# Fourth block's attention: the last batch element in two halves of 256 tokens, and a new order of work on three engines

## The chip, the cores and the metric

The kernel runs on one core of a Trainium2 chip. That core has a matrix engine (PE in the profile, with its weight loads shown as PEld), VectorE (DVE), ScalarE (ACT), GpSimd (POOL) and a queue engine that issues transfers (SP). The engines run on their own and meet only at semaphores. The metric is the device time of one execution in microseconds (us). The kernel before took 2858.22 us, the median of three runs (2849.8 to 2859.19).

## The reference

Four attention blocks run one after the other on four batch elements of 512 tokens with 512 features. The change is in the attention of the fourth block only. It has 16 heads of 32 features and 64 context rows for each element, and it ends with a residual; the MLP that follows is another stage.

```python
x = layer_norm(hidden_states, ln1_w, ln1_b)
q = (x @ q_w + q_b).reshape(B, LQ, H, HD).transpose(0, 2, 1, 3)
k = (encoder_hidden_states @ k_w + k_b).reshape(B, LK, H, HD).transpose(0, 2, 1, 3)
v = (encoder_hidden_states @ v_w + v_b).reshape(B, LK, H, HD).transpose(0, 2, 1, 3)
scores = jnp.einsum('bhqd,bhkd->bhqk', q, k) * scale
scores = jnp.where(mask, scores, mask_value)
attn = jax.nn.softmax(scores, axis=-1)
out = jnp.einsum('bhqk,bhkd->bhqd', attn, v)
out = out.transpose(0, 2, 1, 3).reshape(B, LQ, D)
out = out @ cproj_w + cproj_b
hidden = out + residual
```

Here B is 4, LQ is 512, LK is 64, D is 512, H is 16 and HD is 32.

## The kernel before, in words

Every stage is a function that gives each engine its own instruction list, written out by hand, and a stage ends with a barrier of all engines. The stage of this change is `l3_attention` (L1620). In the profile its tiles are called `l_score`, `l_work` and so on, because the number in a name is left out. The order of the lists is the only schedule there is: an engine that waits for a semaphore holds up everything behind it in its list.

The four elements follow each other; the work of element b+1's normalisation and queries and of element b-1's output is laid between the softmax work of element b. For one element of four token tiles (128 tokens each) the steps are:

- `scale_rows` (L1958, DVE): subtract the mean and divide by the deviation, four tiles. It signals `rows_ready`, on which PE's `turn_norm` and POOL's adding of the output bias to x wait.
- `turn_norm` (PE, four banks), `take_norm` (L1871, ACT, two passes over a bank) and `lows` (L1983, DVE): the transposed, scaled rows as a high and a low part.
- `query` (PE, four banks): twelve matmuls each, three products for each of four slices. `take_query` (L1880, ACT) adds the bias and frees the bank.
- `logits` (PE, one token tile at a time), `shift` (L2003, DVE: add the mask, take the maximum, subtract it), `exps` (L1885, ACT) and `normalise` (L2020, DVE: sum, reciprocal, multiply).
- `turn` (L1766, PE: probabilities of two heads are transposed for all four tiles), `take_turn` (L1889, ACT), `mix` (L1775, PE: probabilities by values, two heads' pairs a bank), `take_mixed` (L1893, ACT: the high part) and `split_mixed` (L2028, DVE: the low part, which frees the bank).
- `out_tile` (L1797, PE: twelve matmuls for one token tile) and `add_out` (L2034, DVE: into x, which frees the bank).

Two PSUM banks (`work`) serve keys, values, queries, mixes and output tiles in turn, two more (`turned`) all transposes, and two `score` tiles the logits. `l3_uses` (L1596) numbers the uses of `work` and `turned` in PE's order. PE waits at each use until the one two before it in the same pair has been freed, so the numbering also decides which engine PE waits for. `roots` (L1867, ACT) takes the square root for the deviations; elements 1 to 3 have theirs before the first `take_query`.

After the loop over elements the last one still has its turning, mixing and output: four groups of two turns and a mix for all 512 tokens, and then four output tiles with nothing else to do.

Of the kernel before, what the change touches and what calls it, by code (L numbers as in the profile page):

```python
# [28 lines left out]
P = 128  # L29
B = 4  # L30
# [1565 lines left out]
def l3_uses():  # L1596
# [3 lines left out]
    for b in range(B):  # L1600
        if b == 0:
            work += [("value", 0), ("value", 1)]
        if b:
            turned += [("turn", b - 1, pair) for pair in range(H // 2)]
            work += [("mix", b - 1, m) for m in range(KT)]
            work += [("out", b - 1, t) for t in range(TPB - 1)]
# [5 lines left out]
        if b + 1 < B:  # L1612
            work += [("query", b + 1, 2), ("query", b + 1, 3)]
    turned += [("turn", B - 1, pair) for pair in range(H // 2)]
    work += [("mix", B - 1, m) for m in range(KT)]
    work += [("out", B - 1, t) for t in range(TPB)]
# [3 lines left out]
def l3_attention(n):  # L1620
# [5 lines left out]
    with ExitStack() as mem:  # L1626
# [37 lines left out]
        def turned_uses(use):  # L1664

            return TURNED[use] // 2 + 1

# [32 lines left out]
        def _(pe):  # L1700
# [65 lines left out]
            def turn(b, pair):  # L1766
# [8 lines left out]
            def mix(b, m):  # L1775
                for pair in (2 * m, 2 * m + 1):
                    use = ("turn", b, pair)
                    pe.wait_ge(turned_free[TURNED[use] % 2], turned_uses(use))
                out = work_bank(("mix", b, m))
                for half in range(2):  # L1780
                    last = pe.matmul(out[2 * HD * half:2 * HD * (half + 1), :], values[:, b, 2 * m + half, :], probs_T[:, 2 * m + half, :],
                                     start=True, stop=True)
                last.then_inc(s["work_done"], 1)

            def turn_and_mix(b):
# [3 lines left out]
                turn(b, 0)  # L1789
                turn(b, 1)  # L1790
                for m in range(GROUPS):
                    if m + 1 < GROUPS:
                        turn(b, 2 * m + 2)
                        turn(b, 2 * m + 3)
                    mix(b, m)

            def out_tile(b, t):  # L1797
                if t == 0:
                    use = ("mix", b, GROUPS - 1)
# [21 lines left out]
            for b in range(B):  # L1821
# [3 lines left out]
                else:  # L1825
                    project_values(0)
                logits(b, 2)
                if b:
                    out_tile(b - 1, 0)
# [3 lines left out]
                if b:  # L1833
                    out_tile(b - 1, 1)
                else:
                    project_values(1)
                if more:
                    turn_norm(b + 1, 2)
                    turn_norm(b + 1, 3)
                logits(b, 3)  # L1840
                if b:
                    out_tile(b - 1, 2)
                if more:
                    query(b + 1, 0)
                    query(b + 1, 1)
                if b:
                    out_tile(b - 1, 3)
                if more:
                    query(b + 1, 2)
                    query(b + 1, 3)  # L1850
                    logits(b + 1, 0)
                    logits(b + 1, 1)
            turn_and_mix(B - 1)
            for t in range(TPB):
                out_tile(B - 1, t)

        @block.scalar
        def _(act):
# [30 lines left out]
            def take_turn(b, pair):  # L1889
                use = ("turn", b, pair)  # L1890
                act.copy(probs_T[:, pair, :], turned_ready(use)).then_inc(turned_free[TURNED[use] % 2], 1)

            def take_mixed(b, m):  # L1893
                act.copy(mixed_hi[:, m, :], work_ready(("mix", b, m))).then_inc(s["mixed_high"], 1)
# [5 lines left out]
            for k in range(KT):  # L1900
                take_norm(0, k)
            for b in range(1, B):
                roots(b)
            for m in range(GROUPS):
                take_query(0, m)
            for b in range(B):
                more = b + 1 < B
                if b:
                    take_turn(b - 1, 0)
                    take_turn(b - 1, 1)  # L1910
                    take_turn(b - 1, 2)
                    take_turn(b - 1, 3)
                    take_mixed(b - 1, 0)
                exps(b, 0)
                if b:
# [5 lines left out]
                    take_mixed(b - 1, 2)  # L1921
                exps(b, 1)
                if b:
                    take_mixed(b - 1, 3)
# [8 lines left out]
            take_turn(B - 1, 0)  # L1933
            take_turn(B - 1, 1)
            for m in range(GROUPS):
                if m + 1 < GROUPS:
                    take_turn(B - 1, 2 * m + 2)
                    take_turn(B - 1, 2 * m + 3)
                take_mixed(B - 1, m)

        @block.vector
        def _(dve):
# [60 lines left out]
            def shift(b, t):  # L2003
# [3 lines left out]
                if t == 0 and b >= 2:  # L2007
                    dve.wait_ge(s["turned_done"], TURNED["turn", b - 2, PAIRS - 1] + 1)
# [19 lines left out]
            def split_mixed(b, m):  # L2028
                use = ("mix", b, m)
                dve.wait_ge(s["mixed_high"], b * GROUPS + m + 1)  # L2030
                dve.tensor_tensor(mixed_lo[:, m, :], work[:, WORK[use] % 2, :], mixed_hi[:, m, :].bitcast(F32), ALU.subtract)\
# [24 lines left out]
            for b in range(B):  # L2056
                more = b + 1 < B
                shift(b, 0)
                if b:
                    split_mixed(b - 1, 0)  # L2060
                shift(b, 1)
                if b:
                    split_mixed(b - 1, 1)
                normalise(b, 0)
                if b:
                    split_mixed(b - 1, 2)
                    split_mixed(b - 1, 3)
# [427 lines left out]
```

## Time and profile before

| | us |
|---|---|
| median of three runs | 2858.22 |
| the profiled execution | 2859.5 |
| its span, first to last instruction | 2857.7 |
| this stage, first DVE instruction to the end of its last `add_out` | 2250.82 to 2475.34 |
| DVE starts the first `shift` of elements 0, 1, 2, 3 | 2292.60, 2330.86, 2376.19, 2420.66 |

The whole kernel keeps PE busy for 94% of the span, DVE for 51%, ACT for 27% and POOL for 13%. In this stage that share says little: in one element's 44.47 us PE is busy for 40.19 us and DVE for 32.38 us, and either waits for the other in turn. The profile's chain of waits starts at the barrier before the last MLP and so says nothing of this stage; it is read from the timelines of its engines, in which a number in brackets is the time that the engine sat idle ahead of an instruction and the instruction that ended it.

### The profile page before, as it was taken

How to read it: one execution, taken by the hardware profiler on the slowest of the kernel's cores; microseconds unless marked ns; L12 is line 12 of the kernel's file. 1: busy time of each engine (PE TensorE's matmuls, PEld its weight loads, DVE VectorE, ACT ScalarE, POOL GpSimd, SP SyncE). 2: the span in 40 equal slices, each digit the busy share in tenths (PEclk: the TensorE clock that was granted, in tenths of full speed). 3: DMA queues.
4: the chain of work that ended last, by engine and by line, in shares of the span. 5: the costliest groups of instructions: out<-in, count | busy, mean ns of one | idle time of the engine just before them, and what ended most of it. 6: DMA issues, size and time to landing. Idle time of an engine off the chain costs nothing. (4 is left out here: it accounts for less than half of the span.)

```text
span 2857.7 us, 30303 instructions
## 1 busy us (share of the span) xinstructions
PE 2676.1 (94%) x12312; PEld 1941.4 (68%) x12312; DVE 1454.7 (51%) x2274; ACT 785.8 (27%) x1363; POOL 380.6 (13%) x246
## 2 busy tenths in 40 slices
PE   9999999999799999889999999879999789799999
PEld 7778777877688887545444444358888656578887
DVE  6465565555854342235445454374344577764442
ACT  4322343123311111115344353431111143331110
POOL 0000000000120000014343343322000310120000
PEclk9999999999999999989999999889999899999999
DMA  4101110110100002021112121020000100100001
GB/s 186 59 30 45 45 60 30 45 44 1 63 15 15 30 0 102 18 53 48 48 48 62 39 59 50 24 107 30 16 15 1 67 1 0 63 1 30 30 1 59
DMA packets 35236, 117.23 MB, mean 41 GB/s; under 512 B 7957, under 2 KB 8086, under 8 KB 25626
## 3 DMA queue, kind: packets, MB, share of 16 engines
q1 hardware_dynamic: 35098, 115.30, 12.2%
q8 instruction: 98, 1.61, 0.2%
q14 instruction: 40, 0.33, 0.0%
HBM read 81.18 MB, written 7.34 MB: 31 GB/s over the span
## 5 line engine op out<-in xcount | busy, mean ns | idle before, releaser
L1534 DVE TENSOR_REDUCE l_top<-l_slot 128x1 f32<-128x512 f32 x256 | 170.4, 679 | 195.9 <-PE l_slot L1345 195.2
L1484 ACT ACTIVATE l_weighed<-l_across 128x512 f32<-128x512 f32 (+1 forms) x320 | 182.8, 594 | 300.0 <-PE l_across L1367 296.4
L546 PE MATMUL l_wide<-l_key_map,l_norm 128*128 128x260 f32 x1024 | 235.3, 383 | 2.7 <-ACT l_norm L701 2.3
L546 PEld LDWEIGHTS l_wide<-l_key_map,l_norm 128*128 128x128 f32 x1024 | 191.8, 190 | 32.1 <-ACT l_norm L701 2.7
L1215 POOL TENSOR_TENSOR l_paired<-l_weighed 128x2048 f32<-128x2048 f32 x32 | 145.5, 4547 | 400.7 <-ACT l_weighed L1484 340.8
L1367 PE MATMUL l_across<-l_q_stack,l_k_stack 99*128 99x512 f32 (+1 forms) x320 | 187.0, 589 | 12.5 <-ACT l_weighed L1484 9.5
L882 DVE TENSOR_TENSOR x<-l_added,x 128x512 f32<-128x512 f32 x128 | 87.0, 687 | 82.1 <-PE l_added L131 60.6
L1345 PE MATMUL l_slot<-l_k_stack,l_q_stack 97*128 97x512 f32 x256 | 113.4, 443 | 16.3 <-DMA l_k_stack<-l_k_parts 8.2
L1367 PEld LDWEIGHTS l_across<-l_q_stack,l_k_stack 99*128 99x128 f32 (+1 forms) x320 | 59.6, 188 | 97.2 <-issue 61.6
L129 PE MATMUL l_added<-l_value_map_hi,l_probs_T_hi 128*128 128x512 f32 x256 | 112.8, 441 | 6.7 <-DVE x L882 2.4
L2269 ACT ACTIVATE l2m_hidden<-l2m_up,columns 128x512 f32<-128x512 f32 x64 | 44.1, 690 | 272.5 <-PE l2m_up L131 262.6
L2269 ACT ACTIVATE l3m_hidden<-l3m_up,columns 128x512 f32<-128x512 f32 x64 | 44.1, 690 | 272.5 <-PE l3m_up L131 261.3
L2269 ACT ACTIVATE l0m_hidden<-l0m_up,columns 128x512 f32<-128x512 f32 x64 | 44.2, 692 | 271.2 <-PE l0m_up L131 258.9
L129 PE MATMUL l3m_up<-l3m_norm_hi,l3m_w1h 128*128 128x512 f32 x256 | 101.2, 395 | 2.4 <-DVE l3m_norm_lo L2334 1.4
L129 PE MATMUL l0m_up<-l0m_norm_hi,l0m_w1h 128*128 128x512 f32 x256 | 100.6, 393 | 2.4 <-DVE l0m_norm_lo L2334 1.4
L130 PE MATMUL l_added<-l_value_map_lo,l_probs_T_hi 128*128 128x512 f32 x256 | 102.2, 399 | 0.0
L131 PE MATMUL l_added<-l_value_map_hi,l_probs_T_lo 128*128 128x512 f32 x256 | 102.0, 398 | 0.0
L129 PE MATMUL l2m_up<-l2m_norm_hi,l2m_w1h 128*128 128x512 f32 x256 | 100.8, 394 | 0.6 <-DVE l2m_norm_lo L2334 0.4
L130 PE MATMUL l3m_up<-l3m_norm_lo,l3m_w1h 128*128 128x512 f32 x256 | 100.4, 392 | 0.0
L131 PE MATMUL l3m_up<-l3m_norm_hi,l3m_w1l 128*128 128x512 f32 x256 | 100.3, 392 | 0.0
L130 PE MATMUL l2m_up<-l2m_norm_lo,l2m_w1h 128*128 128x512 f32 x256 | 100.0, 391 | 0.0
L130 PE MATMUL l0m_up<-l0m_norm_lo,l0m_w1h 128*128 128x512 f32 x256 | 99.9, 390 | 0.0
(375 smaller groups left out, 5970.0 us busy)
## 6 DMA issues: line engine op xcount, KB each, us to landing
l_k_stack<-l_k_parts SPq DMA_DIRECT2D x192, 72.0 KB, 2.0
l_q_stack<-l_q_parts SPq DMA_DIRECT2D x192, 64.0 KB, 2.0
l_wk<-in_weights SPq DMA_DIRECT2D x9, 1024.0 KB, 4.8
l_wv<-in_weights SPq DMA_DIRECT2D x9, 1024.0 KB, 4.8
l_wo<-in_weights SPq DMA_DIRECT2D x9, 1024.0 KB, 4.8
l_wqT<-in_weights SPq DMA_DIRECT2D x8, 1024.0 KB, 7.0
l0m_raw<-in_weights SPq DMA_DIRECT2D x8, 1024.0 KB, 4.7
l2m_raw<-in_weights SPq DMA_DIRECT2D x8, 1024.0 KB, 4.7
```

What stands on the lines that cost most here:

```text
L129: pe.matmul(out, lh, rh, start=start, stop=False)
L130: pe.matmul(out, lh, rl, start=False, stop=False)
L131: return pe.matmul(out, ll, rh, start=False, stop=stop)
L546: last = pe.matmul(wide[:, j, 0:W], norm[:, k, at:at + P], key_map[:, k, b, :, :].rearrange("p h c -> p (h c)"), start=k == 0, stop=k == K ...
L882: dve.tensor_tensor(n.x[:, t, :], added[:, t % 2, :], n.x[:, t, :], ALU.add).then_inc(s["out_added"], 1)
L1215: pool.tensor_tensor(paired[:, :, :], weighed[:, first % RING, :, :], weighed[:, (first + 1) % RING, :, :], ALU.add)\
L1345: pe.matmul(slot[:, i % 2, :], q_stack[0:ROW + 1, g % 2, j, t * P:(t + 1) * P], k_stack[0:ROW + 1, g % 2, j, 0:S], start=True, stop=True). ...
L1367: pe.matmul(across[0:height(c), use % 2, :], k_stack[0:LAST, g % 2, j, keys_of(c)], q_stack[0:LAST, g % 2, j, :], start=True, stop=True).t ...
L1484: act.activation(weighed[0:height(c), (CHUNKS * g + c) % RING, j, :], across[0:height(c), use % 2, :], ACT.Exp)\
L1534: dve.tensor_reduce(top[:, t, j:j + 1], slot[:, i % 2, :], AX.X, ALU.max, negate=True).then_inc(s["top_ready"], 1)
L2269: act.activation(hidden[:, i % 2, :], up[:, m, :], activation, bias=n.col(bias, f * KT + m))\
```

## The change

The instructions and the arithmetic are the same but for the last element, whose turns, mixes, their copies and splits are done for tokens 0 to 255 first, then their two output tiles, then the same for tokens 256 to 511. Each of those instructions there is half as wide and there are twice as many, except the transposes, of which there are as many as before. Everything else is order:

- ACT takes the four queries of element 0 ahead of the roots of elements 1 to 3.
- In elements 1 and 2, ACT finishes all turns and mixes of the element before ahead of its first exponential; DVE splits mixes 0 and 1 between the first two shifts, and 2 and 3 behind the second.
- `lows` moves up: two behind the first `normalise`, two behind the first `add_out` (in element 0 all four lie around the first `normalise`). ACT scales two banks ahead of the third exponential and two behind it.
- PE projects output tile 3 of the element before behind all four queries, not between them, and turns the normalised rows ahead of the first two output tiles. In element 0 two turns of rows come ahead of the values.
- In element 3, ACT takes the first half's first turns and mix ahead of the last exponential, and DVE splits the first half's mixes ahead of the last `normalise`.

```diff
     for b in range(B):
-        if b == 0:
+        if b:
+            turned += [("turn", b - 1, pair, 0) for pair in range(H // 2)]
+            work += [("mix", b - 1, m, 0) for m in range(KT)]
+            work += [("out", b - 1, t) for t in range(TPB - 1)]
+        else:
             work += [("value", 0), ("value", 1)]
...
         if b + 1 < B:
             turned += [("norm", b + 1, k) for k in range(KT)]
-            work += [("query", b + 1, 0), ("query", b + 1, 1)]
+            work += [("query", b + 1, m) for m in range(KT)]
...
+    for half in range(2):
+        turned += [("turn", B - 1, pair, half) for pair in range(H // 2)]
+        work += [("mix", B - 1, m, half) for m in range(KT)]
+        work += [("out", B - 1, t) for t in (2 * half, 2 * half + 1)]
...
+        def tiles_of(b, half):
+
+            return range(TPB) if b + 1 < B else range(2 * half, 2 * half + 2)
+
+        def tokens_of(b, half):
+
+            tiles = tiles_of(b, half)
+            return slice(tiles[0] * P, (tiles[-1] + 1) * P)
...
-                    pe.wait_ge(s["probs_ready"], (b + 1) * TPB)
-                out = turned_bank(("turn", b, pair))
-                for t in range(TPB):
+                    pe.wait_ge(s["probs_ready"], b * TPB + tiles_of(b, half)[-1] + 1)
+                out = turned_bank(("turn", b, pair, half))
+                for t in tiles_of(b, half):
...
+                for side in range(2):
+                    last = pe.matmul(out[2 * HD * side:2 * HD * (side + 1), tokens], values[:, b, 2 * m + side, :],
+                                     probs_T[:, 2 * m + side, tokens], start=True, stop=True)
...
-                else:
-                    project_values(0)
-                logits(b, 2)
-                if b:
-                    out_tile(b - 1, 0)
+                    logits(b, 2)
                 if more:
                     turn_norm(b + 1, 0)
                     turn_norm(b + 1, 1)
                 if b:
-                    out_tile(b - 1, 1)
+                    out_tile(b - 1, 0)
                 else:
-                    project_values(1)
+                    project_values(0)
                 if more:
                     turn_norm(b + 1, 2)
                     turn_norm(b + 1, 3)
+                if b:
+                    out_tile(b - 1, 1)
+                else:
+                    logits(b, 2)
+                    project_values(1)
                 logits(b, 3)
                 if b:
                     out_tile(b - 1, 2)
                 if more:
-                    query(b + 1, 0)
-                    query(b + 1, 1)
+                    for m in range(GROUPS):
+                        query(b + 1, m)
                 if b:
                     out_tile(b - 1, 3)
...
-            turn_and_mix(B - 1)
-            for t in range(TPB):
-                out_tile(B - 1, t)
+            for half in range(2):
+                turn_and_mix(B - 1, half)
+                out_tile(B - 1, 2 * half)
+                out_tile(B - 1, 2 * half + 1)
...
+            for m in range(GROUPS):
+                take_query(0, m)
             for b in range(1, B):
                 roots(b)
-            for m in range(GROUPS):
-                take_query(0, m)
...
                 exps(b, 2)
-                if more:
-                    for k in range(KT):
-                        take_norm(b + 1, k)
+                if more and b:
+                    take_norm(b + 1, 2)
+                    take_norm(b + 1, 3)
+                if not more:
+                    for pair in range(4):
+                        take_turn(b, pair, 0)
+                    take_mixed(b, 0, 0)
                 exps(b, 3)
```

ScalarE at the start of the stage, before: `l_deviation` are the roots of elements 1 to 3, `l_queries` the four queries of element 0.

```order
L1878 ACTIVATE l_turned<-l_turned,columns 128x512
L1869 ACTIVATE l_deviation<-l_second 128x4 x3
L1882 ACTIVATE l_queries<-l_work,columns 128x512 x4
L1887 ACT_TABLE_LOAD
L1887 ACTIVATE l_probs<-l_probs 128x1024 x3
```

The same place after:

```order
L1890 ACTIVATE l_turned<-l_turned,columns 128x512
L1894 ACTIVATE l_queries<-l_work,columns 128x512 x4
L1881 ACTIVATE l_deviation<-l_second 128x4 x3
L1899 ACT_TABLE_LOAD
L1899 ACTIVATE l_probs<-l_probs 128x1024 x2
```

The queries no longer stand behind the roots, and two exponentials instead of three stand ahead of the first `take_norm`.

VectorE at the start of element 1, before: three rows are a `shift` (or, with `l_total`, a `normalise`), `l_mixed_lo` is a split of element 0's mixes.

```order
L2013 TENSOR_TENSOR l_probs<-l_score,l_mask 128x1024
L2016 TENSOR_REDUCE l_top<-l_probs 128x16
L2017 TENSOR_TENSOR l_probs<-l_probs,l_top 128x1024
L2031 TENSOR_TENSOR l_mixed_lo<-l_work,l_mixed_hi 128x512
L2013 TENSOR_TENSOR l_probs<-l_score,l_mask 128x1024
L2016 TENSOR_REDUCE l_top<-l_probs 128x16
L2017 TENSOR_TENSOR l_probs<-l_probs,l_top 128x1024
L2031 TENSOR_TENSOR l_mixed_lo<-l_work,l_mixed_hi 128x512
L2023 TENSOR_REDUCE l_total<-l_probs 128x16
L2024 RECIPROCAL l_inverse<-l_total 128x16
L2025 TENSOR_TENSOR l_probs<-l_probs,l_inverse 128x1024
L2031 TENSOR_TENSOR l_mixed_lo<-l_work,l_mixed_hi 128x512 x2
```

The same place after (`l_norm_lo` is `lows` of element 2):

```order
L2037 TENSOR_TENSOR l_probs<-l_score,l_mask 128x1024
L2040 TENSOR_REDUCE l_top<-l_probs 128x16
L2041 TENSOR_TENSOR l_probs<-l_probs,l_top 128x1024
L2055 TENSOR_TENSOR l_mixed_lo<-l_work,l_mixed_hi 128x512 x2
L2037 TENSOR_TENSOR l_probs<-l_score,l_mask 128x1024
L2040 TENSOR_REDUCE l_top<-l_probs 128x16
L2041 TENSOR_TENSOR l_probs<-l_probs,l_top 128x1024
L2055 TENSOR_TENSOR l_mixed_lo<-l_work,l_mixed_hi 128x512 x2
L2047 TENSOR_REDUCE l_total<-l_probs 128x16
L2048 RECIPROCAL l_inverse<-l_total 128x16
L2049 TENSOR_TENSOR l_probs<-l_probs,l_inverse 128x1024
L2010 TENSOR_TENSOR l_norm_lo<-l_turned,l_norm_hi 128x512 x2
```

The second shift now stands behind two splits, and the first two `lows` stand ahead of the third shift.

VectorE at the end of the stage, before (`x<-l_work,x` is an `add_out`):

```order
L2023 TENSOR_REDUCE l_total<-l_probs 128x16
L2024 RECIPROCAL l_inverse<-l_total 128x16
L2025 TENSOR_TENSOR l_probs<-l_probs,l_inverse 128x1024
L2038 TENSOR_TENSOR x<-l_work,x 128x512
L2031 TENSOR_TENSOR l_mixed_lo<-l_work,l_mixed_hi 128x512 x4
L2038 TENSOR_TENSOR x<-l_work,x 128x512 x4
```

The same place after:

```order
L2055 TENSOR_TENSOR l_mixed_lo<-l_work,l_mixed_hi 128x256 x4
L2047 TENSOR_REDUCE l_total<-l_probs 128x16
L2048 RECIPROCAL l_inverse<-l_total 128x16
L2049 TENSOR_TENSOR l_probs<-l_probs,l_inverse 128x1024
L2062 TENSOR_TENSOR x<-l_work,x 128x512 x2
L2055 TENSOR_TENSOR l_mixed_lo<-l_work,l_mixed_hi 128x256 x4
L2062 TENSOR_TENSOR x<-l_work,x 128x512 x2
```

Four half splits stand ahead of the last `normalise`, and the four output adds come in two pairs with the other four half splits between them.

## Rows read from the trace of the kernel before

**Rows 1.** Stretches: length, busy us and instructions by engine, granted clock, DMA share, GB/s.

```profile
2330.86:2376.19 45.33, 40.53 (x194) 29.57 (x193) 35.33 (x42) 18.51 (x28) 6.46 (x5) 1.00 0.00 1
2376.19:2420.66 44.47, 40.19 (x194) 29.63 (x193) 32.38 (x36) 18.51 (x28) 0.00 (x0) 1.00 0.00 1
2420.66:2475.34 54.68, 45.56 (x216) 31.39 (x214) 35.32 (x40) 17.29 (x28) 0.00 (x0) 0.97 0.00 0
2278.90:2285.50 6.60, 2.89 (x7) 2.31 (x8) 4.77 (x14) 1.45 (x4) 1.65 (x2) 0.50 0.00 0
1121.80:1125.20 3.40, 2.79 (x13) 2.80 (x14) 1.89 (x6) 1.19 (x2) 0.00 (x0) 0.50 0.93 349
```

**Rows 2.** Timeline of PE, element 0's queries, logits: start, us, instruction, [idle before, releaser].

```profile
2282.61 0.79 PE L129 MATMUL l_work<-l_norm_hi,l_wq_hi 128*128 128x512 f32 x1 [6.69 <-ACT l_queries L1882]
2285.76 0.40 PE L130 MATMUL l_work<-l_norm_lo,l_wq_hi 128*128 128x512 f32 x1
2290.57 3.72 PE L1762 MATMUL l_score<-l_keys,l_queries 128*128 128x256 f32 x16 [0.78 <-ACT l_queries L1882]
```

**Rows 3.** Timeline of DVE, the rows of element 1 and element 0's first shift.

```profile
2281.86 1.92 DVE L1964 TENSOR_SCALAR l_rows<-x,l_mean_var,l_spread 128x512 f32<-128x512 f32 x4
2292.60 1.22 DVE L2013 TENSOR_TENSOR l_probs<-l_score,l_mask 128x1024 f32<-128x1024 f32 x1 [8.83 <-PE l_score L1762]
```

**Rows 4.** Timeline of DVE in element 2: a split, a shift, an add, a normalise.

```profile
2381.74 0.69 DVE L2031 TENSOR_TENSOR l_mixed_lo<-l_work,l_mixed_hi 128x512 fp32r<-128x512 f32 x1 [1.82 <-ACT l_mixed_hi L1894]
2390.47 1.21 DVE L2013 TENSOR_TENSOR l_probs<-l_score,l_mask 128x1024 f32<-128x1024 f32 x1
2394.12 0.68 DVE L2038 TENSOR_TENSOR x<-l_work,x 128x512 f32<-128x512 f32 x1
2394.72 1.21 DVE L2023 TENSOR_REDUCE l_total<-l_probs 128x16 f32<-128x1024 f32 x1
2397.39 1.28 DVE L1986 TENSOR_TENSOR l_norm_lo<-l_turned,l_norm_hi 128x512 fp32r<-128x512 f32 x2
```

**Rows 5.** Waits, the whole stage: us in total, times, longest.

```profile
DVE l_norm_lo L1986 <- ACT l_turned L1878: 4.4, 6, 1.0
PE l_score L1762 <- ACT l_queries L1882: 3.1, 4, 0.8
```

**Rows 6.** Timeline of ACT in element 2: an exponential, then the first two banks' scaling.

```profile
2394.23 1.06 ACT L1887 ACTIVATE l_probs<-l_probs 128x1024 f32<-128x1024 f32 x1 [5.71 <-DVE l_probs L2017]
2395.20 0.76 ACT L1877 ACTIVATE l_norm_hi<-l_turned,columns 128x512 fp32r<-128x512 f32 x1
2396.52 0.78 ACT L1877 ACTIVATE l_norm_hi<-l_turned,columns 128x512 fp32r<-128x512 f32 x1
```

**Rows 7.** Timelines of DVE, POOL and PE, end of element 1.

```profile
2367.38 2.26 DVE L2025 TENSOR_TENSOR l_probs<-l_probs,l_inverse 128x1024 f32<-128x1024 f32 x1
2366.01 6.02 POOL L1697 TENSOR_TENSOR x<-x,l_bo_row 128x512 f32<-128x512 f32 x4 [34.72 <-DVE l_rows L1964]
2370.30 0.50 PE L129 MATMUL l_work<-l_norm_hi,l_wq_hi 128*128 128x512 f32 x1 [0.57 <-DVE x L2038]
```

**Rows 8.** Timeline of PE at the tail: turns, a group, the first output matmul.

```profile
2452.32 3.30 PE L1771 MATMUL l_turned<-ident,l_probs 128*128 128x128 f32 x16 [4.33 <-DVE l_probs L2025]
2456.97 1.09 PE L1771 MATMUL l_turned<-ident,l_probs 128*128 128x128 f32 x8
2457.99 1.08 PE L1781 MATMUL l_work<-l_probs_T,l_values 128*64 128x512 f32 x4
2463.37 0.50 PE L129 MATMUL l_work<-l_wo_hi,l_mixed_hi 128*128 128x512 f32 x1 [1.41 <-DVE l_mixed_lo L2031]
```

**Rows 9.** Groups by line and shape: busy us, mean ns; then one tile's durations in ns.

```profile
L1891 ACT COPY l_probs_T<-l_turned 128x512 f32<-128x512 f32 x32 | 17.5, 594 | 20.0 <-PE l_turned L1771 19.9
L1055 DVE TENSOR_TENSOR l_soft<-l_score,l_top x4: 424/424/425, 1173.4 to 1200.0; 128x256 f32<-128x256 f32 x4
```

**Rows 10.** Timeline of PE after a wait in the second block's stage.

```profile
1122.41 3.86 PE L260 MATMUL l_turn_turned<-ident,l_turn_rows 128*128 128x128 f32 x21 [3.09 <-DVE l_turn_rows L201]
```

More of the change, by code:

```diff
@@ L1773, in turn, with mix, turn_and_mix @@
                 last.then_inc(s["turned_done"], 1)
-            def mix(b, m):
+            def mix(b, m, half):
                 for pair in (2 * m, 2 * m + 1):
-                    use = ("turn", b, pair)
+                    use = ("turn", b, pair, half)
                     pe.wait_ge(turned_free[TURNED[use] % 2], turned_uses(use))
[L1779 to L1782, printed above, removed]
+                out, tokens = work_bank(("mix", b, m, half)), tokens_of(b, half)
+                for side in range(2):
+                    last = pe.matmul(out[2 * HD * side:2 * HD * (side + 1), tokens], values[:, b, 2 * m + side, :],
+                                     probs_T[:, 2 * m + side, tokens], start=True, stop=True)
                 last.then_inc(s["work_done"], 1)
-            def turn_and_mix(b):
+            def turn_and_mix(b, half=0):
                 if b == 0:
@@ L1887, in exps, with take_turn, take_mixed @@
                 act.activation(probs[:, b % 2, t, :, :], probs[:, b % 2, t, :, :], ACT.Exp, scale=SCALE).then_inc(s["exped"], 1)
[L1889 to L1894, printed above, removed]
+            def take_turn(b, pair, half=0):
+                use, tokens = ("turn", b, pair, half), tokens_of(b, half)
+                act.copy(probs_T[:, pair, tokens], turned_ready(use)[:, tokens]).then_inc(turned_free[TURNED[use] % 2], 1)
+            def take_mixed(b, m, half=0):
+                tokens = tokens_of(b, half)
+                act.copy(mixed_hi[:, m, tokens], work_ready(("mix", b, m, half))[:, tokens]).then_inc(s["mixed_high"], 1)
             roots(0)
@@ L2067, in _ @@
                     split_mixed(b - 1, 3)
+                if b == 0:
+                    lows(b + 1, 0)
+                    lows(b + 1, 1)
+                normalise(b, 0)
+                if b == 0:
+                    lows(b + 1, 2)
+                    lows(b + 1, 3)
+                elif more:
+                    lows(b + 1, 0)
+                    lows(b + 1, 1)
                 shift(b, 2)
@@ L2070, in _ @@
                     add_out(b - 1, 0)
+                    if more:
+                        lows(b + 1, 2)
+                        lows(b + 1, 3)
                 else:
@@ L2073, in _ @@
                 normalise(b, 1)
-                if more:
-                    lows(b + 1, 0)
-                    lows(b + 1, 1)
                 if b:
@@ L2080, in _ @@
                     take_values(1)
-                if more:
-                    lows(b + 1, 2)
-                    lows(b + 1, 3)
                 shift(b, 3)
@@ L2086, in _ @@
                     add_out(b - 1, 2)
+                if not more:
+                    add_out(b - 1, 3)
                 normalise(b, 2)
@@ L2089, in _ @@
                     scale_rows(b + 2)
+                if not more:
+                    for m in range(GROUPS):
+                        split_mixed(b, m, 0)
                 normalise(b, 3)
-                if b:
+                if b and more:
                     add_out(b - 1, 3)
+            add_out(B - 1, 0)
+            add_out(B - 1, 1)
             for m in range(GROUPS):
-                split_mixed(B - 1, m)
-            for t in range(TPB):
-                add_out(B - 1, t)
+                split_mixed(B - 1, m, 1)
+            add_out(B - 1, 2)
+            add_out(B - 1, 3)
 def mlp_stage(n, tag, scale, offset, row, first, second, bias, activation, kind="layer", eps=1e-5, src_dram=None, kept=None, out_dram=None):
```

76 lines of the change are left out of this document (36 added, 40 removed).

## The prediction, made before the changed kernel ran

> **What bounds the kernel now.** The page's chain of waits begins only at the last MLP's barrier, so I read the stage by itself: first a table of stretches from one element's first `shift` to the next one's, then the engines' timelines in them. Elements 1 and 2 take 45.33 and 44.47 us, element 3's first shift to the stage's end 54.68 [rows 1]; element 0 takes 38.26, from its first shift at 2292.60 to 2330.86, where the next stretch begins. In none is an engine busy throughout; the length is a chain that changes engines. In elements 1 and 2 it runs on VectorE from the first shift to the third tile's output add (`add_out` 2), because that add frees the bank for the second query; then on PE through four groups of twelve matmuls (queries 1 to 3 and the last output tile) and the logits; and back to the next first shift. What counts is therefore VectorE's idle time up to that add, and PE's afterwards. Before the first shift PE waits 6.69 us for ScalarE [rows 2], and VectorE 8.83 for PE [rows 3].
>
> I add up changes against the profiled execution (2859.5 us, span 2857.7) and take the sum off the median, 2858.22.
>
> **The start of the stage: -8.2 us.** PE stood 6.69 us because the first query's bank was behind the roots in ScalarE's list, and those wait for VectorE's moments [rows 2]. With the queries first, the wait goes. It also cost clock: from 2278.90 to 2285.50 the granted clock is 0.50, that is 1.2 GHz [rows 1], and the seven matmuls from 2282.61 to 2285.76 took 3.15 us [rows 2]. At full clock twelve take 2.7 us (the four tail groups and the last add end 11.97 us after the first output matmul at 2463.37 [rows 8], at 2475.34 [rows 1]; less 1.1 for the last drain and add, a quarter of it), so seven take 1.6. Gain 6.69 + 1.55 = 8.25, and the first shift is ready for PE at 2284.35. What is late next is VectorE: the rows of element 1, done at 2283.78 [rows 3], now need a root that stands behind the fourth query. That query is taken a tile of logits ahead of the shift, 2.03 us (2290.57 [rows 2] to 2292.60 [rows 3]), at 2282.3; root, reciprocal and rows bring 2284.4. Both meet, so -8.2. Bounds: -8.8, all the idle time [rows 3], and -6.7, without the clock's part.
>
> **Element 0: +2.5.** A shift takes 3.65 us (2390.47 to 2394.12), an add 0.60, a normalise 2.67 [rows 4]; these go on unchanged. But the first two `lows` now follow two shifts directly, with the normalise behind them. ScalarE must first take an exponential (0.97 to the next instruction) and then two passes over a bank (1.32 a bank) [rows 6]. So VectorE waits 0.97 + 1.32 + 0.15 for signals = 2.45, and for the second bank 1.32 - 0.60 = 0.7. Before, waiting for lows was 4.4 us in three elements, 1.5 each [rows 5]. Net +1.65. Next, POOL adds the bias to x as soon as rows are ready, now beside element 0's first shift, where VectorE used to be idle. A two-tensor SBUF instruction beside that work took 2.26 us [rows 7], the shift's passes 1.21 [rows 4]: 0 to +1.0 for the shift's subtraction; I take +0.6, as only one of its three passes is of that kind. The GPSIMD Engine Reference of the Trainium skill (Specifications) says that POOL's path to SBUF is shared with VectorE instructions that have two SBUF inputs; the 2.26 us row agrees, and by that rule the price would be the full +1.0. Last, PE waits about 5 us for the first lows and will turn the next rows and the third tile's logits at 1.2 GHz, 0 to +0.8; I take +0.25, as VectorE still has a normalise and two lows to do. From the fourth shift on the chain is as before.
>
> **Elements 1 and 2: +0.5 and +1.4.** The wait for the first split (1.82 [rows 4]) stays. The second split now follows it and needs two more turns (1.02 from turn to mix), a mix and a copy: about 1.4 of waiting, where a shift used to lie. Lows 2 and 3 stand behind the third shift, but ScalarE's scaling of these banks stands behind that shift's exponential: 0.97 + 1.32 + 0.15, less the add of 0.60 in between, 1.85; then 0.7. Old waiting for lows was 1.5. Together 1.4 + 1.85 + 0.7 - 1.5 = +2.45. On PE the last output tile now lies behind the fourth query, so its copy is hidden and the 0.8 us wait before the logits [rows 5] goes, with 0.2 for the restart: -1.0. Element 2: +1.4. Element 1 was 0.86 longer than element 2 [rows 1]: its fourth query waited for `add_out` 3, which stood behind a multiply of 2.26 us [rows 7]; with output tile 3 last, the query no longer needs that bank: +0.5. Bounds: -1.9 and -1.0 if the new waits of VectorE vanish, +1.4 and +2.4 if PE's part gives nothing.
>
> **The last element and the tail: -3.5.** Before: 31.66 us to the first turn (2452.32), 11.05 to the first output matmul (2463.37) [rows 8], 11.97 to the end; 54.68. The first turns came after a PE wait of 4.33, at half clock: sixteen in 3.30 us where eight take 1.02 to the next mix [rows 8]. Now the first half's turning and mixing runs beside VectorE's second half of softmax. On VectorE up to the third normalise I count four shifts (14.6), waits (1.82 + 1.4), four splits and four adds (4.8), three normalises (8.0): 30.7 us. Then four half splits; 256 columns from PSUM take 0.424 us [rows 9]; the third and fourth wait for mixes whose banks the first two free, with a copy each: +2.6, to 33.3. Two output tiles run then, 5.45, over the last normalise: 38.8. The second half's turns and mixes have half of PE's 2.02 us a group (2456.97 to 2459.0, by the 1.02 to the mix and 1.0 for it [rows 8]), so 4 x 1.05, plus the 1.41 us drain of copy and split [rows 8] and 0.2: 5.9. Then two tiles, 5.45, and the last add, 1.1: 51.2. Copies of half size are not in the trace: between 0.30 and 0.594 us [rows 9]; I take 0.42, as VectorE's. At the upper end the second half's chain is 11.05 less about 1.3 of half clock, 9.7 in place of 5.9, and the tail gives +0.3.
>
> **PE's new gaps: +0.8.** Query 0 of the next element needs the bank that `add_out` 1 frees, and that add now comes just ahead of the fourth shift. By the sums above PE then idles about 3.5 us before query 0 and 1.5 before query 1, in element 0 about 2.7 before query 2. A wait of 3.09 us elsewhere [rows 10] was followed by 0.50 granted over 3.4 us [rows 1]. In such a stretch a busy PE loses 1.7 us, most of it covered by the 1.5 us wait before query 1. Bounds: 0, and 3.3 for each of three gaps (a low stretch of 6.6 us as at 2278.90 [rows 1], all busy), 10. I take 0.8.
>
> Sum: -8.2 + 2.5 + 0.5 + 1.4 - 3.5 + 0.8 = -6.5 us, which is 2853.0 for the profiled execution and 2851.7 for the median.
>
> **Rivals.** About 0.3%, or 8.6 us, is what a measurement of this kernel can tell from no change.
>
> A, faster: the waits for lows and splits are half of what I put down, since ScalarE is seldom more than one copy behind, and the clock stays up: -8.2 + 1.3 - 0.5 + 0.4 - 3.5 = -10.5, 2847.7; with one of these alone, near 2849. For it: in elements 1 and 2 ScalarE is busy for 18.51 us only [rows 1]. Against: the waits are single chains of exponential and scaling, whose lengths are in [rows 6].
>
> B, the halves are no cheaper than wholes (the upper end above): -6.5 + 3.8 = -2.7, 2855.5. For it: a copy is 594 ns [rows 9], with an unknown fixed part. Against: the 0.424 us row.
>
> C, slower: PE's clock. If it falls in the gaps of elements 1 and 2 and stays at 1.2 GHz through query 1 to the logits, each chain of 4 x 2.7 and the 2 us of a logits tile [rows 2, 3] doubles: 2 x 12.8 = +25.6 in place of the +0.8, 2876.5. It decides when the low level lasts so long that over 8.0 us are lost in each of the two elements (half of the 7.3 of gain and the 8.6 to be told). Against: the stretch at 2278.90 lasted 6.6 us and ended while PE worked. The Trainium skill's page TensorE: Matmul & The Clock Gate (HAM oscillation) warns that a matrix engine that waits between short bursts starts each burst at half rate, which speaks against this change; the 0.50 rows agree that a wait can do it. By that rule each of the three gaps has its low stretch of 3.4 us, 3 x 1.7 = 5.1 in place of 0.8, and the time would be 2856.0.
>
> **How the numbers follow.** Forecast 0.40, A 0.36, B 0.17, C 0.07. The forecast's own range is 2850 to 2855. A counts as faster, forecast and B as no change, C as slower: 0.36, 0.57, 0.07. Low end 2846 takes in nearly all of A, high end 2857.5 all of B; what is left out is C and the ends of A.
>
> **What would show it.** Right: no wait of 6 us ahead of PE's third query, and the first shift at about 2284; first shifts then 40.8, 45.8 and 45.9 us apart; VectorE waits of about 2.4 and 0.7 for lows in element 0 and 1.9 and 0.7 in the next two; 51 us from element 3's first shift to the last add; one PE wait of 3 to 4 us before each query 0 of elements 2 and 3. Wrong: a first shift later than 2286; a distance over 48 us; a stretch from 0.5 granted clock that reaches the logits; second-half turning and mixing longer than 7 us.

## The result and the profile after

The changed kernel takes 2850.58 us (median of 22 runs, 2843.63 to 2855.43); the kernel before 2856.06 (22 runs), 5.5 us more. The ratio estimated from the runs, which is not that of the two medians (0.9981), is 0.9974, 95% interval 0.9967 to 0.9981: 0.26% faster, inside the 0.3% that I called no change, though the interval reaches 0.33%. The forecast was 2851.7. The profiled execution took 2844.22, its span 2842.4.

From here on I measure the stage in its own trace: "front" is from element 0's first query matmul to its first shift, a "distance" lies between the first shifts of neighbouring elements, the "tail" is from element 3's first shift to the end of the last output add. The rest of the program is the same in all kernels below, but it isn't equally long from one execution to the next: the first query matmul starts anywhere from 2261.3 to 2273.8 us, and behind the stage lie 380.5 to 383.4 us. The stage is shorter by 4.7 us in the traces, the whole by 5.4 to 9.4 (the interval times 2856). The traces are one execution against one, and the stage itself isn't equally long from one execution to the next, as the clock shows below; where the rest of the difference comes from, no run here shows.

| | front | distance 0 | 1 | 2 | tail | stage |
|---|---|---|---|---|---|---|
| before | 22.42 | 38.26 | 45.33 | 44.47 | 54.68 | 205.16 |
| after | 14.20 | 42.30 | 46.77 | 45.68 | 51.50 | 200.45 |
| difference | -8.22 | +4.04 | +1.44 | +1.21 | -3.18 | -4.71 |

The stretches of the changed kernel, each from one first shift to the next (columns as in [rows 1]), answer to [rows 1]:

```profile
2275.51:2317.81 42.30, 31.23 (x129) 20.51 (x129) 35.04 (x41) 12.16 (x16) 11.96 (x8) 0.88 0.00 1
2317.81:2364.58 46.77, 42.21 (x194) 31.78 (x193) 35.51 (x41) 18.80 (x28) 6.04 (x4) 0.93 0.00 1
2364.58:2410.26 45.68, 41.09 (x194) 30.91 (x193) 32.47 (x36) 18.69 (x28) 0.00 (x0) 0.96 0.00 1
2410.26:2461.76 51.50, 45.67 (x232) 31.30 (x230) 35.77 (x44) 18.54 (x40) 0.00 (x0) 1.00 0.00 0
```

Elements 1 and 2 had a granted clock of 1.00 before and have 0.93 and 0.96 now, and PE is busy for longer with the same 194 matmuls. The tail went the other way, from 0.97 to 1.00.

**The start.** PE's timeline, answering to [rows 2], and VectorE's first shift, answering to [rows 3]:

```profile
2261.31 0.50 PE L129 MATMUL l_work<-l_norm_hi,l_wq_hi 128*128 128x512 f32 x1 [0.60 <-DVE l_keys L2003]
2273.28 3.72 PE L1774 MATMUL l_score<-l_keys,l_queries 128*128 128x256 f32 x16 [0.78 <-ACT l_queries L1894]
2275.51 1.22 DVE L2037 TENSOR_TENSOR l_probs<-l_score,l_mask 128x1024 f32<-128x1024 f32 x1
```

No wait of 6.69 us stands ahead of a query, and the first shift follows rows that VectorE has just written, without a wait where 8.83 us stood. It comes 14.20 us after the first query matmul; in the times of the kernel before that is 2284.38, where 2284.4 was foreseen.

**Element 0.** VectorE's subtraction in the first shift, the first two `lows` and the third shift, then POOL's bias add, and PE's third query and ScalarE's scaling of it:

```profile
2278.03 2.35 DVE L2041 TENSOR_TENSOR l_probs<-l_probs,l_top 128x1024 f32<-128x1024 f32 x1
2286.45 0.69 DVE L2010 TENSOR_TENSOR l_norm_lo<-l_turned,l_norm_hi 128x512 fp32r<-128x512 f32 x1 [2.43 <-ACT l_turned L1890]
2287.79 0.69 DVE L2010 TENSOR_TENSOR l_norm_lo<-l_turned,l_norm_hi 128x512 fp32r<-128x512 f32 x1 [0.65 <-ACT l_turned L1890]
2292.27 1.21 DVE L2037 TENSOR_TENSOR l_probs<-l_score,l_mask 128x1024 f32<-128x1024 f32 x1
...
2275.56 5.96 POOL L1709 TENSOR_TENSOR x<-x,l_bo_row 128x512 f32<-128x512 f32 x4 [6.03 <-DVE l_rows L1988]
...
2307.68 0.79 PE L129 MATMUL l_work<-l_norm_hi,l_wq_hi 128*128 128x512 f32 x1 [2.42 <-ACT l_queries L1894]
...
2312.23 0.69 ACT L1894 ACTIVATE l_queries<-l_work,columns 128x512 f32<-128x512 f32 x1 [4.02 <-PE l_work L131]
```

The waits for `lows` are 2.43 and 0.65, where 2.45 and 0.7 were foreseen. The subtraction takes 2.35 us in place of 1.22 while POOL adds the bias. The third shift doesn't wait for PE.

**Elements 1 and 2.** VectorE's waits in element 1, PE's first query in each element, and the stretches around PE's new gaps:

```profile
2323.36 0.69 DVE L2055 TENSOR_TENSOR l_mixed_lo<-l_work,l_mixed_hi 128x512 fp32r<-128x512 f32 x1 [1.81 <-ACT l_mixed_hi L1907]
2325.39 0.69 DVE L2055 TENSOR_TENSOR l_mixed_lo<-l_work,l_mixed_hi 128x512 fp32r<-128x512 f32 x1 [1.34 <-ACT l_mixed_hi L1907]
2340.87 0.69 DVE L2010 TENSOR_TENSOR l_norm_lo<-l_turned,l_norm_hi 128x512 fp32r<-128x512 f32 x1 [1.83 <-ACT l_turned L1890]
2342.21 0.69 DVE L2010 TENSOR_TENSOR l_norm_lo<-l_turned,l_norm_hi 128x512 fp32r<-128x512 f32 x1 [0.65 <-ACT l_turned L1890]
...
2346.23 0.80 PE L129 MATMUL l_work<-l_norm_hi,l_wq_hi 128*128 128x512 f32 x1 [3.50 <-DVE x L2062]
2393.00 0.80 PE L129 MATMUL l_work<-l_norm_hi,l_wq_hi 128*128 128x512 f32 x1 [3.52 <-DVE x L2062]
...
2307.60:2311.20 3.60, 3.52 (x9) 2.80 (x10) 3.56 (x7) 0.60 (x2) 0.45 (x1) 0.54 0.00 0
2346.00:2350.00 4.00, 3.77 (x9) 3.01 (x10) 3.93 (x5) 0.15 (x1) 0.00 (x0) 0.50 0.00 0
2350.00:2354.00 4.00, 4.00 (x16) 3.18 (x15) 3.89 (x7) 1.60 (x2) 0.00 (x0) 0.77 0.00 0
2392.90:2396.50 3.60, 3.50 (x9) 2.81 (x10) 3.53 (x4) 0.00 (x0) 0.00 (x0) 0.54 0.00 0
2396.50:2400.00 3.50, 3.50 (x17) 2.79 (x16) 3.43 (x6) 1.64 (x2) 0.00 (x0) 1.00 0.00 0
```

All four waits of VectorE are within 0.1 us of the forecast (1.82, 1.4, 1.85, 0.7), and PE's gap ahead of query 0 is the 3.5 foreseen. In all three gaps the granted clock is at half, 1.2 GHz, when PE resumes (stretches of 0.50 and 0.54, first matmuls of 0.79 and 0.80 us where 0.50 is usual). In element 1 it stays low past 2350; in element 2 it is back at 2396.5. So element 1's +1.44 holds a price of the clock and element 2's +1.21 none, as `warm` shows below.

**The tail.** PE's second half, from the first turn to the first output matmul; VectorE's and ScalarE's half-width work:

```profile
2449.20 0.60 PE L1783 MATMUL l_turned<-ident,l_probs 128*128 128x128 f32 x4
2455.23 0.50 PE L129 MATMUL l_work<-l_wo_hi,l_mixed_hi 128*128 128x512 f32 x1 [0.92 <-DVE l_mixed_lo L2055]
...
2452.96 0.42 DVE L2055 TENSOR_TENSOR l_mixed_lo<-l_work,l_mixed_hi 128x256 fp32r<-128x256 f32 x1 [0.74 <-ACT l_mixed_hi L1907]
...
L1903 ACT COPY l_probs_T<-l_turned 128x256 f32<-128x256 f32 x16 | 5.2, 374 | 13.2 <-PE l_turned L1783 13.2
```

Turning and mixing a half takes 6.03 us (2449.20 to 2455.23) where the whole took 11.05 [rows 8]; a half-width copy takes 374 ns where the whole takes 594 [rows 9].

### The profile page after: what moved, and what is told of

Its sections match the earlier page's. It is cut to its first block and busy times, and to the rows that moved or that the text cites. A ratio compares the mean times of both kernels' runs of the same rounds, so it can differ in the third digit from the quotient of the medians.

```text
span 2842.4 us, 30357 instructions
## 1 busy us (share of the span) xinstructions
PE 2674.1 (94%) x12328; PEld 1941.7 (68%) x12328; DVE 1457.1 (51%) x2278; ACT 787.2 (28%) x1375; POOL 381.6 (13%) x246
## 5 line engine op out<-in xcount | busy, mean ns | idle before, releaser
L131 PE MATMUL l2m_up<-l2m_norm_hi,l2m_w1l 128*128 128x512 f32 x256 | 100.3, 392 | 0.0
```

The costliest lines, as they stand in the source:

```text
L131: return pe.matmul(out, ll, rh, start=False, stop=stop)
```

## The experiments

Eight kernels; their anchors, in us, each from one traced execution, beside the ratio of their time to the kernel before. The first four ran on one chip and the last four on another, each beside the kernel before there.

| | front | distance 0 | 1 | 2 | tail | stage | ratio (interval) |
|---|---|---|---|---|---|---|---|
| front_only | 14.21 | 39.46 | 45.33 | 44.47 | 54.74 | 198.21 | 0.9973 (0.9959 to 0.9988) |
| tail_only | 24.17 | 37.57 | 45.34 | 44.46 | 51.45 | 202.99 | 0.9978 (0.9967 to 0.9990) |
| front_and_tail | 14.20 | 39.46 | 45.34 | 44.47 | 51.45 | 194.92 | 0.9952 (0.9937 to 0.9967) |
| no_front | 22.50 | 40.52 | 46.96 | 45.82 | 51.51 | 207.31 | 0.9999 (0.9987 to 1.0012) |
| queries_together | 14.19 | 39.53 | 43.42 | 43.42 | 51.46 | 192.02 | 0.9955 (0.9938 to 0.9972) |
| warm | 14.19 | 41.66 | 45.69 | 45.67 | 51.46 | 198.67 | 0.9970 (0.9959 to 0.9981) |
| rows_early | 16.71 | 41.85 | 45.75 | 46.74 | 51.48 | 202.53 | 0.9998 (0.9984 to 1.0012) |
| best | 16.37 | 37.88 | 43.44 | 43.45 | 51.46 | 192.60 | 0.9955 (0.9939 to 0.9972) |

**front_only**: the kernel before, with the four queries ahead of the roots.

```diff
-            for b in range(1, B):
-                roots(b)
             for m in range(GROUPS):
                 take_query(0, m)
+            for b in range(1, B):
+                roots(b)
```

> The kernel before with one edit: ScalarE takes element 0's four queries ahead of the roots of elements 1 to 3. Theory (the parts add up): from the first query matmul to the last output add the stage took 205.2 us before and 200.5 after; here the first shift comes 8.2 us earlier, POOL's bias add then costs the first shift 1.1, and the rest is as before: 198.1 us, 7.1 less, ratio about 0.9975, as good as the whole change. Rival (the early start is given back, because an element cannot be shorter than its VectorE work): 203 us or more, ratio 0.999 to 1.000.

Front 14.21 and stage 198.21. In the stage this edit alone brings more (-6.95) than the whole change; by the ratios, 0.9973 and 0.9974, the two are equal. Distance 0 grew by 1.20, in a loop that wasn't touched: the first subtraction takes 2.36 us there too, beside POOL's bias add, which ran from 2286.74 to 2292.70. So that price belongs to the start, not to the new loop.

```profile
2289.21 2.36 DVE L2017 TENSOR_TENSOR l_probs<-l_probs,l_top 128x1024 f32<-128x1024 f32 x1
```

**tail_only**: the change's halves and its element 3, everything ahead of it in the old order.

```diff
-            for m in range(GROUPS):
-                take_query(0, m)
             for b in range(1, B):
                 roots(b)
+            for m in range(GROUPS):
+                take_query(0, m)
...
-                    for m in range(GROUPS):
-                        query(b + 1, m)
+                    query(b + 1, 0)
+                    query(b + 1, 1)
                 if b:
                     out_tile(b - 1, 3)
                 if more:
+                    query(b + 1, 2)
+                    query(b + 1, 3)
...
```

> The changed kernel with only element 3 and the tail in the new form; roots first and elements 0 to 2 in the old order. Theory: element 3's first shift to the last add takes 51.5 us as in the changed kernel and not 54.7, all before it as in the kernel before, 202.0 us for the stage, ratio 0.9989. Rival (the tail gained only because it came at another phase of the clock, or because the new element 2 left PE and VectorE in another state): 53.5 to 55 us for that stretch, ratio 0.9995 to 1.000.

Tail 51.45, -3.23. Its front is 1.75 longer than before with the same instructions: the wait for ScalarE was 0.35 longer and the clock was low for longer behind it, see the last section.

**front_and_tail**: both of these, the loops of elements 0 to 2 as before (the diff is tail_only without its first part).

> The two edits above together, elements 0 to 2 in the old order. Theory: 205.2 - 7.1 - 3.2 = 194.9 us for the stage, ratio 0.9964, faster than the changed kernel by about 5.5 us, since its new order in elements 0 to 2 costs 4.0 + 1.4 + 1.2 less the 1.1 of POOL. Rival (the new order of the elements is needed for the early start to count): 199 us or more, ratio 0.9975 or above.

Stage 194.92 against an expected 194.9. The two gains add up, and the new order of elements 0 to 2 costs the changed kernel 5.5 us (2.84 + 1.43 + 1.21). By the ratios the gain over the changed kernel is just visible: the intervals only touch, at 0.9967.

**no_front**: the change without the move at the start (the first part of tail_only's diff alone).

> The changed kernel with one edit undone: roots ahead of element 0's queries again. Theory: the start is as before (first shift about 22.4 us after the first query matmul), POOL adds while VectorE is idle, elements 0 to 2 keep the new order's waits (2.4 and 0.7 us for lows in element 0, 1.3 for the second split, 1.8 and 0.65 for lows in elements 1 and 2), the tail 51.5: 207.5 us for the stage, 206 to 209 by where the low clock falls, ratio 1.001. Rival (the longer elements come from the early start, not from the order): 199 to 202 us, ratio 0.998.

Stage 207.31, 2.15 longer than before, and a ratio of 1: elements 0 to 2 lose 5.24 (2.26 + 1.63 + 1.35) and the tail gives 3.17. Here the first subtraction isn't beside POOL, and distance 0 is still 2.26 longer than before. The waits for lows are those of the changed kernel (2.43 and 0.65), and the third shift waits 0.75 us for logits that PE computed at half clock (first row). But behind PE's wait ahead of the third query, 2.38 us here and 2.42 in the changed kernel, the clock stays up:

```profile
2307.00:2312.00 5.00, 5.00 (x14) 3.50 (x16) 4.18 (x6) 2.52 (x4) 0.00 (x0) 0.50 0.00 0
...
2326.93 0.50 PE L129 MATMUL l_work<-l_norm_hi,l_wq_hi 128*128 128x512 f32 x1 [2.38 <-ACT l_queries L1894]
2326.00:2330.00 4.00, 3.07 (x13) 2.55 (x14) 3.90 (x9) 1.45 (x3) 0.00 (x0) 1.00 0.01 2
```

So what a gap costs by the clock belongs to an execution, and not to the order alone.

**queries_together**: front_and_tail, with the one part of the new order that was to save PE time, all queries ahead of output tile 3.

```diff
                 if more:
-                    query(b + 1, 0)
-                    query(b + 1, 1)
+                    for m in range(GROUPS):
+                        query(b + 1, m)
                 if b:
                     out_tile(b - 1, 3)
                 if more:
-                    query(b + 1, 2)
-                    query(b + 1, 3)
                     logits(b + 1, 0)
```

> The changed front and tail, and for elements 0 to 2 the mix in one piece as in the kernel before, but with all four queries in one go and the third out tile behind them. If the half of the prediction that made the elements cheaper (TensorE's queries freed of the out tile, 1.0 us each in elements 1 and 2, and the 0.86 us stall of element 1's last query gone) is right by itself, then first-shift distances of 39.5, 43.5 and 43.4 us against 39.46, 45.34 and 44.47 with the old loops, and a stage of 192.0 us against 194.9. The rival: the queries wait for VectorE's buffers anyway, and the distances stay at 45.3 and 44.5, the stage at 194.9.

Stage 192.02, distances 43.42 and 43.42. Its elements 1 and 2 in stretches, and then two rows of front_and_tail, PE's fourth query for element 2 and the logits behind it:

```profile
2327.54:2370.96 43.42, 39.94 (x194) 29.70 (x193) 35.42 (x41) 18.51 (x28) 6.46 (x5) 1.00 0.00 1
2370.96:2414.38 43.42, 39.96 (x194) 29.71 (x193) 32.37 (x37) 18.51 (x28) 0.00 (x0) 1.00 0.00 1
```

```profile
2361.84 0.50 PE L129 MATMUL l_work<-l_norm_hi,l_wq_hi 128*128 128x512 f32 x1 [0.57 <-DVE x L2075]
2365.63 3.72 PE L1776 MATMUL l_score<-l_keys,l_queries 128*128 128x256 f32 x16 [0.78 <-ACT l_queries L1897]
```

Both waits of PE are gone in queries_together (element 2 had only the second), and the distances are 1.92 and 1.05 us shorter than front_and_tail's, at a granted clock of 1.00. So the term was right, and what overlaid it in the changed kernel were VectorE's waits and the clock. The stage is 2.9 us shorter than front_and_tail's; the ratios can't tell the two apart. This one too is faster than the kernel before; against the changed kernel the intervals overlap a little (0.9967 to 0.9972), and it is the stage that is 8.4 us shorter.

**warm**: the change, and PE kept busy through its gaps with 16 and 24 transposes of the identity, whose results nobody reads.

```diff
...
                     for m in range(GROUPS):
+                        if b == 0 and m == 2:
+                            keep_warm(b, 16)
+                        if b and m == 0:
+                            keep_warm(b, 24)
                         query(b + 1, m)
```

> The changed kernel with added transposes of the identity matrix into an idle bank, whose results nobody reads: 16 between the second and third query in element 0, 24 ahead of the first query in elements 1 and 2, so that TensorE is busy in its new gaps. If the delay of element 0's third query and element 1's first one comes from the clock that falls to half after the gap, the first-shift distances go from 42.3, 46.8 and 45.7 to 40.7, 45.7 and 45.7 us, and the stage from 200.5 to about 197.8. The rival: the queries are late by the chain through ScalarE and VectorE, whatever the clock, and the added work only stands in their way: 200.5 or longer.

PE's added transposes (L1768) ahead of element 1's and element 0's queries, then the granted clock around them, and earlier in element 0:

```profile
2348.72 2.81 PE L1768 MATMUL l_turned<-ident 128*128 128x128 f32 x24 [0.32 <-DVE l_norm_lo L2021]
2351.89 0.50 PE L129 MATMUL l_work<-l_norm_hi,l_wq_hi 128*128 128x512 f32 x1 [0.37 <-DVE x L2073]
2314.84 0.50 PE L129 MATMUL l_work<-l_norm_hi,l_wq_hi 128*128 128x512 f32 x1 [0.67 <-ACT l_queries L1905]
...
2314.50:2318.00 3.50, 3.16 (x14) 2.60 (x15) 3.43 (x8) 0.95 (x3) 0.09 (x1) 1.00 0.02 5
2296.00:2299.50 3.50, 3.50 (x10) 2.29 (x11) 2.71 (x5) 1.42 (x3) 0.00 (x0) 0.50 0.00 0
```

The first matmul of each query takes 0.50 us again, not 0.79 or 0.80, and the clock there is 1.00. Elements 1 and 2 take 45.69 and 45.67, equal now: element 1's 46.77 held 1.08 of clock, element 2's 45.68 none. In element 0 the stretch from the third shift to the next first shift is 24.07 (2299.41 to 2323.48) where the changed kernel had 25.54 (2292.27 to 2317.81): 1.47 of clock. In no_front, whose clock stayed up there, it is 24.05. The distance fell by only 0.64, because the low stretch behind PE's first long wait, before the third tile's logits, lasted longer here (last row) and made the third shift 0.83 late. The rival, that the added work only stands in the way, falls by the stage, which is 1.78 us shorter than the changed kernel's; the ratios, 0.9970 and 0.9974, can't tell the two apart. In elements 1 and 2 the same gaps were followed by half clock in the changed kernel, in no_front and in rows_early, and here, with PE kept busy, by a full one: idleness of PE is the cause there. In element 0 this run alone doesn't show it, as no_front's clock stayed up without added work. Read this way, the low clock cost about 2.6 us (1.47 + 1.08 + 0) in the traced execution of the changed kernel.

**rows_early**: the change, with element 1's row scale (and so POOL's bias add) right behind its moments.

```diff
             moments(1)
+            scale_rows(1)
             moments(2)
             moments(3)
-            scale_rows(1)
...
-            for m in range(GROUPS):
-                take_query(0, m)
-            for b in range(1, B):
+            take_query(0, 0)
+            roots(1)
+            for m in range(1, GROUPS):
+                take_query(0, m)
+            for b in range(2, B):
                 roots(b)
```

> The changed kernel, but the next element's row scale (VectorE's four divisions and GpSimd's bias add behind them) stands right behind that element's moments, ahead of the first shift, so that GpSimd's bias add no longer runs beside the first shift's subtraction. If the memory path that both share is what made that subtraction 2.35 us long, it takes 1.2 us again, the first distance goes from 42.3 to 41.2 us and the stage from 200.5 to 199.3. The rival: the bias add slows the moments or the row scale by as much, or the first shift is late by the moved work: 200.5.

VectorE's row scale and first subtraction, POOL's two bias adds, and PE's third tile of logits in element 0 and query 0 in element 2:

```profile
2272.02 1.07 DVE L1982 TENSOR_SCALAR l_second<-l_mean_var 128x4 f32<-128x4 f32 x1
2273.58 3.38 DVE L1990 TENSOR_SCALAR l_rows<-x,l_mean_var,l_spread 128x512 f32<-128x512 f32 x4
2286.35 1.23 DVE L2043 TENSOR_TENSOR l_probs<-l_probs,l_top 128x1024 f32<-128x1024 f32 x1
...
2270.50 5.26 POOL L1709 TENSOR_TENSOR x<-x,l_bo_row 128x512 f32<-128x512 f32 x4
2277.05 4.97 POOL L1709 TENSOR_TENSOR x<-x,l_bo_row 128x512 f32<-128x512 f32 x4 [1.28 <-DVE l_rows L1990]
...
2296.64 3.33 PE L1774 MATMUL l_score<-l_keys,l_queries 128*128 128x256 f32 x8
2399.86 0.80 PE L129 MATMUL l_work<-l_norm_hi,l_wq_hi 128*128 128x512 f32 x1 [3.53 <-DVE x L2064]
```

Both theories held in part. The subtraction, now clear of POOL's adds, is back at 1.23, so their running beside it is what lengthened it. But the row scale now runs beside POOL's earlier bias add and takes 3.38 in place of 1.92 [rows 3], the front is 2.51 longer, and the kernel is slower than the change (0.9998 against 0.9974). Distance 0 fell by 0.45 only, as PE's third tile of logits, at half clock, took 3.33 us here and 2.37 in the changed kernel. Distances 1 and 2 show 45.75 and 46.74: this time the low clock cost element 2 a microsecond and element 1 nothing.

**best**: queries_together and rows_early in one.

> Both of the edits that should pay together: the changed front and tail, the old mix in one piece with all queries in one go, and the row scale ahead of the first shift. If both add up, the stage takes 192.0 - 1.1 = 190.9 us, 14.3 less than before, and the ratio to the kernel before is 0.9935 to 0.994. If the queries gain nothing, 193.8; if neither does, 194.9 and a ratio of 0.995.

Stage 192.60, 1.7 more than expected: distance 0 gains 1.65 on queries_together and the front loses 2.18. The second edit brings nothing; queries_together alone is the version to keep.

## Why the prediction was right or wrong

The time fell within the range, 1.1 us from the forecast, and the difference is below 0.3%, as forecast. By its steps it was 1.8 us too hopeful about the stage (-6.5 against -4.7), which the median doesn't show. That the median came so near is partly luck: the kernel before itself measured 2856.06 this time, 2.2 less than the 2858.22 that I took the sum off, and from there the sum would have led to 2849.6.

- **The start, -8.2**: -8.22; front_only gives -8.21.
- **Element 0, +2.5**: +2.57 when the 1.47 of clock in its later part is set apart. Inside it, the subtraction was mis-sized, +1.13 in place of +0.6. I had argued that only one of the three passes is of the kind that suffers, and halved the price; it is one pass, and it pays the full price. That the sum fits all the same is luck: the waits for lows and the half clock ahead of the third tile's logits were put at 1.65 and 0.25 and come to 1.44 together, the second of them to nothing, as the third shift did not wait for PE.
- **Elements 1 and 2, +0.5 and +1.4**: +0.36 (46.77 less 1.08 of clock, against 45.33) and +1.21. VectorE's waits and PE's gain are both seen singly, in the timeline and in queries_together.
- **The tail, -3.5**: -3.18. The second half's chain took 6.03, taken as 5.9 (its own terms add up to 5.8). Copies of half size were taken as 0.42 and are 0.374. Rival B falls.
- **PE's new gaps, +0.8**: about +2.6 (1.47 + 1.08 + 0, by warm). This is the step that failed, by size. Gaps and low stretches came where they were put, but I let the wait before query 1 cover most of it. In element 0 it is the third query that comes out of the gap, and nothing behind it waits for anything but its end; in element 1 the low stretch lasted through all of query 0. The 2.6 is the price in one execution; in no_front the gap of element 0 had none.
- **Rival A** falls: the waits are not half. Its sum was also smaller than its words: it took off 1.0 to 1.2 an element, where half of the waits is 1.6 in element 0 and 2.0 in each of the next two, which would have made near -13. **Rival C** falls in size, not in kind: the clock does fall in each gap, but it was back before query 2 in both elements.

The Trainium skill's page TensorE: Matmul & The Clock Gate (HAM oscillation) describes a loop whose matrix engine starts at half rate after each wait. The rows of 0.50 and 0.54 in the changed kernel's three gaps agree, no_front's 1.00 behind the third query's wait doesn't. The price that I worked out by that rule, 5.1, was too high, since what lies behind a stretch covered all of it in element 2 and part of it in element 1.

## What to carry to other kernels

An order that packs one engine's work ahead of another's opens gaps on the second: price each gap twice, as a wait and as a stretch at half clock behind it, and ask of every instruction in that stretch what covers it. Allow for that second price to be paid in one execution and not in another. Try the parts of a large reordering singly; here two of them are worth 10.2 us together, a third 2.9 more, and the rest cost 8.4 (200.45 against 192.02). When work on POOL starts earlier, look up which instruction of VectorE it now runs beside: a subtraction of two SBUF operands and a row scale paid here, a maximum did not.

## What the runs showed of the hardware

- The low clock behind the same gap isn't equally long from one execution to the next. Behind the wait at the start, with the same instructions, seven of a query group's matmuls ran at half clock before [rows 2]; in tail_only the wait was 7.04 us and thirteen matmuls in a row took 0.79 or 0.63 us. VectorE's first shift came 1.75 us later, 0.35 of it by the longer wait:

```profile
2275.73 0.79 PE L129 MATMUL l_work<-l_norm_hi,l_wq_hi 128*128 128x512 f32 x1 [7.04 <-ACT l_queries L1897]
2281.02 0.63 PE L129 MATMUL l_work<-l_norm_hi,l_wq_hi 128*128 128x512 f32 x1
2282.09 0.40 PE L129 MATMUL l_work<-l_norm_hi,l_wq_hi 128*128 128x512 f32 x1
```

- A PE wait of 2.42 us can be enough (element 0's third query): the granted clock was 0.54 from 2307.60 to 2311.20, with PE busy for 3.52 of these 3.60 us. It need not be: in no_front 2.38 us at the same place left the clock at 1.00. In rows_early, behind 2.42 us again, the first matmul took 0.50, and those from 2316.77 to 2319.33 took 0.63 each: the clock fell about a microsecond after PE had resumed.
- Beside POOL's bias add, VectorE's subtraction with two SBUF operands took 2.35 us in place of 1.22, and POOL's four adds 5.96 in place of the 4.97 of rows_early's second set. The first shift's mask add, which reads the logits from PSUM, and its maximum kept their 1.22 each beside the same POOL work. A row scale with one tensor operand did suffer (3.38 against 1.92 for four), and a 128x4 addition, also in rows_early, took 1.07 us where 0.17 is its usual time. The Trainium skill's page SBUF — State Buffer (SBUF: two separate sides) says that one side locks the shared ports for a whole instruction and the other waits; the extra 1.13 us is near one of POOL's adds, 1.24 (4.97 by four), which agrees.
